# Issuing the result's store and x's load from ScalarE's queue instead of SyncE's

## The diff under test

The function store leaves SyncE's program, and load_x stays there only for the first four batches. ScalarE gets a function that waits until VectorE has added the result, issues its store, and then issues the load of the x four batches on. It is called in every turn between the casts of h2 transposed and the cast of the first half of v, and at the end of the last turn. The last batch's two stores stay on SyncE.

```diff
@@ SyncE
-            def store(b):
-                sp.wait_ge(s.added, RT * (b.n + 1))
-                sp.dma_start(out_v[b.n], result[:, :, :]).then_inc(s.stored, 16)
-
...
-            def turn(b, norm0, load, finish):
-                a, e = after(b, 2), after(b, -1)
+            def turn(b, norm0):
+                a = after(b, 2)
                 if norm0:
                     write_k(a)
                 write_norms(b)
                 if norm0:
                     read_k(a)
                 read_norms(b)
-                if finish:
-                    store(e)
-                    if load:
-                        load_x(after(e, 4))
...
-            turn(FIRST, True, False, False)
+            turn(FIRST, True)
             for n in range(1, B - 1):
-                turn(batch(n), n + 2 < B, n + 3 < B, True)
-            store(batch(B - 2))
+                turn(batch(n), n + 2 < B)
@@ ScalarE
+            def store_and_load(e):
+                act.wait_ge(s.added, RT * (e.n + 1))
+                act.dma_start(out_v[e.n], result[:, :, :]).then_inc(s.stored, 16)
+                x = after(e, 4)
+                if x.n < B:
+                    act.dma_start(xt[x.x][:, :, :], x_v[x.n]).then_inc(x_in[x.x], 16)
+
...
                 normalised(c, xt[c.x], (h2, s.h2_done), 1, s.shift2)
                 high_h2t(c)
+                if finish:
+                    store_and_load(e)
                 high_v(b, 0)
...
                     high(s.kt_done, b.n + m + 1, kt_hi[:, m, :], bank[LAST_KT_BANK[m]][:, 0:C], s.kt_hi_done)
+                store_and_load(e)
```

## What the kernel has to compute

```python
def _L0_gnn_ref(x, wq, wk, wm, bm):             # wm is adj
    q = einsum('c,bcn->bn', wq, x)
    k = einsum('c,bcn->bn', wk, x)
    scores = leaky_relu(q[:, None, :] + k[:, :, None], 0.01)
    att = softmax(scores, axis=-1)
    agg = einsum('bcn,bmn->bcm', x, att)
    return relu(einsum('oc,bcm->bom', wm, agg) + bm[None, :, None])

def _L1_gnn_ref(h, causal_mask, W_lang, W_grav, W_V, W_O, gate_logit, log_sigma):
    # causal_mask is adj
    z_l, z_g, v = h @ W_lang.T, h @ W_grav.T, h @ W_V.T
    zn = z_l / max(norm(z_l), EPS)
    A_l = maximum(zn @ zn.T, 0) * not_eye
    A_g = exp(-squared_distances(z_g) / (2 * sigma**2)) * not_eye
    K = w_l * row_stochastic(A_l * causal_mask) + (1 - w_l) * row_stochastic(A_g * causal_mask)
    return (K @ v) @ W_O.T

h = maximum(layernorm(x), 0)
x = x + _L0_gnn_ref(h, wq, wk, adj, bm)
h = maximum(layernorm(x), 0)
x = x + _L1_gnn_ref(h, adj, W_lang, W_grav, W_V, W_O, gate_logit, log_sigma)
```

## Baseline

| what | value |
|---|---|
| median of 3 runs | 1097.06 us (1096.51 to 1097.65) |
| profiled execution: its own time | 1097.55 us |
| its span, first to last instruction | 1095.8 us |
| granted TensorE clock, mean | 1.0 |
| VectorE busy | 907.0 us (83%) |
| ScalarE busy | 605.2 us (55%) |
| DMA, mean over the span | 53 GB/s |
| xt<-in_x, 32 loads of 512 KB | median 6.8 us from issue to landing |
| out_x<-result, 31 stores of 512 KB | median 5.9 us |
| k_rows<-k_scratch, 31 reads of 320 KB | median 3.8 us |
| stage_b<-norm_scratch, 31 reads of 256 KB | median 4.9 us |

### Its profile

One profiled execution on the slowest core, in us unless ns is written; L12 is line 12 of the kernel. 1 busy time (PEld: TensorE's weight loads), 2 busy tenths in 40 slices (PEclk: granted clock), 3 DMA queues, 4 the chain that ended last, 5 costly groups with the idle time before them and its releaser, 6 DMA issues. The chain is left out here.

```text
span 1095.8 us, 19318 instructions
## 1 busy us (share of the span) xinstructions
PE 1080.8 (99%) x7161; PEld 979.9 (89%) x7161; DVE 907.0 (83%) x2702; ACT 605.2 (55%) x1150; POOL 75.2 (7%) x139
## 2 busy tenths in 40 slices
PE   8989999999999999999999999999999999999998
PEld 5979999889899899999999999999999999989886
DVE  5768888888788888888889888889878888878776
ACT  4556555556555556554656554655555655655542
POOL 1000000000000000000000000000000000000000
PEclk9999999999999999999999999999999999999999
DMA  6110221211221211222211222210222210122101
GB/s 230 33 22 1 61 61 61 61 17 46 61 61 61 62 17 46 60 61 61 61 26 37 60 62 61 61 47 17 59 61 61 61 55 8 59 61 61 42 29 39
DMA packets 38701, 57.95 MB, mean 53 GB/s; under 512 B 11728, under 2 KB 12240, under 8 KB 38608
## 3 DMA queue, kind: packets, MB, share of 16 engines
q1 hardware_dynamic: 38608, 56.72, 18.5%
HBM read 39.78 MB, written 16.92 MB: 52 GB/s over the span
## 5 line engine op out<-in xcount | busy, mean ns | idle before, releaser
L340 PE MATMUL bank<-gt_hi,pw_hi 128*128 128x258 f32 x512 | 145.9, 285 | 3.7 <-DVE pw_lo L833 3.5
L342 PE MATMUL bank<-gt_hi,pw_lo 128*128 128x258 f32 x512 | 144.6, 282 | 0.0
L341 PE MATMUL bank<-gt_lo,pw_hi 128*128 128x258 f32 x512 | 144.5, 282 | 0.0
L833 DVE TENSOR_TENSOR t_lo<-bank,t_hi 128x512 fp32r<-128x512 f32 x128 | 88.2, 690 | 34.0 <-ACT t_hi L639 32.9
L639 ACT CAST v_hi<-bank 128x512 fp32r<-128x512 f32 x64 | 37.6, 587 | 138.2 <-PE bank L319 138.2
L628 ACT ACTIVATE yt<-bank,rinv_col 128x256 f32<-128x256 f32 x128 | 53.5, 470 | 108.7 <-DVE rinv_col L902 108.7
L317 PE MATMUL bank<-m_hi,h2t_hi 128*128 128x512 f32 x256 | 104.2, 407 | 0.0
L317 PE MATMUL bank<-t_hi,h2t_hi 128*128 128x512 f32 x256 | 102.6, 401 | 0.0
L597 ACT ACTIVATE h<-xt,shift,rstd 128x512 f32<-128x512 f32 x128 | 97.3, 810 | 8.3 <-DVE shift L863 7.3
L340 PEld LDWEIGHTS bank<-gt_hi,pw_hi 128*128 128x128 f32 x512 | 96.7, 189 | 5.3 <-DVE t_lo L833 3.2
L319 PE MATMUL bank<-m_hi,h2t_lo 128*128 128x512 f32 x256 | 101.2, 395 | 0.0
(11 more groups left out here) (160 smaller groups left out, 3058.1 us busy)
## 6 DMA issues: line engine op xcount, KB each, us to landing
xt<-in_x SPq DMA_DIRECT2D x32, 512.0 KB, 6.8
out_x<-result SPq DMA_DIRECT2D x31, 512.0 KB, 5.9
k_rows<-k_scratch SPq DMA_DIRECT2D x31, 320.0 KB, 3.8
stage_b<-norm_scratch SPq DMA_DIRECT2D x31, 256.0 KB, 4.9
stage_a<-in_wl SPq DMA_DIRECT2D x4, 256.0 KB, 5.0
stage_b<-in_wg SPq DMA_DIRECT2D x1, 1024.0 KB, 8.2
yn<-in_wo_t SPq DMA_DIRECT2D x2, 256.0 KB, 8.6
xt<-in_wv SPq DMA_DIRECT2D x1, 512.0 KB, 9.5
```

Of the source, the lines that this page charges most:

```text
L340: nc.tensor.matmul(dst, pw_hi[:, j, ms], gt_hi[:, j, :], start=(j == 0), stop=False)
L341: nc.tensor.matmul(dst, pw_hi[:, j, ms], gt_lo[:, j, :], start=False, stop=False)
L342: last = nc.tensor.matmul(dst, pw_lo[:, j, ms], gt_hi[:, j, :], start=False, stop=(j == FT - 1))
L833: nc.vector.tensor_tensor(dst, src, f(hi), ALU.subtract).then_inc(done, 1)
```

## A guess before measuring

The prediction took TensorE to bound the kernel, busy 1080.8 of 1095.8 us. It added 29 turns times 0.03 us, about +1 us, to 1097.06 and forecast 1097.9 us, range 1095.6 to 1105.

## Timing with the edit

Run time went up by 0.95%.

The kernel became slower: 1106.7 us median (1105.13 to 1110.3, four runs) against 1096.95 us before in the same comparison, a ratio of 1.0095 with a 95% interval of 1.0081 to 1.011, so about 10 us. The profiled execution took 1106.49 us with a span of 1104.7 us, 8.9 us more than the span before.

What follows compares the result with a forecast made beforehand.

Steps and rivals of the forecast that it cites:

- TensorE bounds the kernel and nothing taken off SyncE's queue shortens a turn: Steady turn of 32.63 us: TensorE's matmuls follow one another; only its small waits, 3.5 us for pw_lo, could be won.
- the two issues fit into ScalarE's idle time ahead of the v cast: Between the h2t and v casts: issues of about 0.43 and 0.47 us fit in 2.17 us idle, some 0.8 over.
- the broadcast of k is what could reach TensorE: Broadcast issued at 536.80: store and load, now from a second queue, may share its transfer engines; 0.7 us delay is hidden.
- the delay is a few tenths, mostly hidden: Delay of k's broadcast in each turn: 29 turns times 0.03 us, about +1 us on 1097.06.
- The strongest way to slower: Broadcast of k loses 1 us more to sharing, half past the slack: 29 times 0.5 us, about 1111; slower overall 0.33.
- in five turns: TensorE's waits for pw_lo before the change: said to total 3.5 us and fall in five turns.
- in ten turns: ScalarE's waits for q_col before the change: said to occur already in ten turns.

## Review

### Why the prediction was wrong

The main cause of the measured 0.95%: on ScalarE's queue the store of the result, and the load of x behind it, no longer stand behind the broadcast of k, and in the turns in which the small write of k to scratch lands late the store overtakes that broadcast by 0.3 to 1.2 us. The broadcast then takes 4.7 to 5.5 us, where it took 3.5 to 4.4 us in the same turns before, VectorE and ScalarE make the attention weights later, and TensorE, which bounds the kernel, waits for them. Six such turns, of the 28 full ones behind the first, hold 6.4 of the 8.3 us that these lost anew. With one wait added, which holds the store until the write of k has landed, the loss fell from 0.95% to 0.18%; with both transfers issued from ScalarE after the broadcast had landed it was gone (0.9984 of the time before, 0.9974 to 0.9995).

Point by point:

- That TensorE bounds the kernel and nothing taken off SyncE's queue shortens a turn: right. A turn without a stall takes 32.63 us before and after.
- That the two issues fit into ScalarE's idle time ahead of the v cast: right. The cast still starts 2.17 us after the one before it, and with two small issues put there alone, and the store and load left on SyncE, the kernel took 0.9998 of the time before (0.9989 to 1.0008).
- That the broadcast of k is what could reach TensorE, since store and load may now share the transfer engines with it: right, and it is what happened.
- That the delay is a few tenths, mostly hidden, at a cost of 29 turns times 0.03 us: this step failed. It was sized on one turn, in which k's write had landed in 1.4 us and the broadcast was issued 0.5 us ahead of the store. For the 16 turns of that kind it held: the broadcast took 4.1 us on the mean instead of 3.8, and they lost 0.02 us each more than before. But in six turns the write of k takes 2.5 to 3.4 us, the broadcast goes out 0.3 to 1.2 us behind the store, and the slack is used up already: ScalarE waited for q_col in each of them before. Those turns lost 0.4 us each before and 1.5 us each after.
- The strongest way to slower, half a us past the slack in each of 29 turns and 1111 us, named the sharing, but not the overtaking. Its size came out at 0.30 us on the mean (8.3 us over 28 turns), and its spread was wrong: the six turns with the late write lost 1.1 us each anew, the 16 with the write on time 0.02 us.
- That the waits lie "in five turns" and "in ten turns": misread. The lines count waits. Two of TensorE's five waits for pw_lo (1.9 of the 3.5 us) and two of ScalarE's ten for q_col fall ahead of the turns, in the start of the kernel.

The warning was in the profile before. Eight of ScalarE's ten waits for q_col fall in the turns, and six of these eight in just the six turns with the late write of k (the other two in turns 7 and 30, where the write was on time and the broadcast itself took 5.8 and 5.3 us). To ask what those turns have in common would have shown the late write, and that in just those turns only SyncE's order of issue kept the store behind the broadcast.

The Trainium skill's page "DMA: Bandwidth & Descriptors", section "Issuing engines are not separate DMA queues", says that transfers started by different engines run on the same 16 DMA engines and interleave, and that starting them from several engines saves only issue time. The traces agree with the sharing: the store got faster (4.8 us instead of 5.9) and the broadcast of k slower (4.3 us instead of 3.8). On the saving the measurement goes further: here nothing was saved, and the second queue, used this early, cost 0.95%.

### What to carry to other kernels

A single queue is also a rule of precedence: here two transfers that were in no hurry moved from behind an urgent one to another engine's queue, and ran beside it, and ahead of it whenever the urgent one was late. So size such a move on the turns that already stall, not on a typical one, and look at what varies from turn to turn. Where a bulk transfer has time, tie it to the landing of the urgent one: here the same two issues, placed behind the broadcast, turned a loss of 0.95% into a gain of 0.16%.

### What the hardware showed that was not expected

The write of k, 2.5 KB in 128 rows of 20 bytes, lands in 1.4 us in most turns, and in 2.5 to 3.4 us in six that come at nearly equal distances. In just these six, in both traces, an instruction packet of 16 KB on queue q8 runs while the write is under way. The kernel before, window 959.5 to 963.6 us, in turn 28 (queue, kind: packets, MB, share; then the landing):

```profile
q8 instruction: 1, 0.02, 1.9%
...
k_scratch<-qk SPq DMA_DIRECT2D x1, 2.5 KB, 3.3
```

And window 993.9 to 996 us, a turn later, where no such packet is listed:

```profile
k_scratch<-qk SPq DMA_DIRECT2D x1, 2.5 KB, 1.4
```

That the program's own instructions delay the write is an inference from this coincidence; no run changed it. Nor is it the only cause: in some turns of these two traces the write took 1.8 to 2.7 us with no such packet. The slow broadcasts of turns 7 and 30 go with a packet of the same kind, of 8 KB on queue q14: in the kernel before one began within 0.1 us of the broadcast's issue, and k_rows took 5.8 and 5.3 us instead of about 3.8. Yet one in turn 17, 0.15 us behind the issue, delayed nothing (3.6 us).
